# Second image on ScalarE's DMA queue, second bias product ahead of pair 1's keys, fewer operations between keys and key products on ScalarE, pair 3 normalised by GpSimd

## The chip, the cores and the metric

One Trainium2 chip, all 8 of its cores. Each core runs the same program on one of the eight images; nothing is exchanged between cores. The metric is device time in microseconds of the slowest core, as the median of three executions.

## The reference

Each image has 256 channels and 32 x 32 pixels, which are 1024 tokens of 256 values. In float32:

```python
x = x + conv(_ln_c(x))                 # linear attention, 8 heads of 32
    # Q, K = elu(w x + b) + 1 ; V = (wv x + bv) / L
    # KV = K^T V ; Z = 1 / (Q . sum(K) + eps) ; out = wo (Q KV Z L) + bo
t = tokens(x)
t = t + ffn(_ln_t(t))                  # 8 experts, each a 256 x 256 matrix
    # gate = softmax(x Wg + bg) - 0.25 sigmoid(x Wt + bt), kept where >= 0, divided by its sum
    # result = sum over e of weight_e * (x W_e + b_e)
```

## The kernel before

The 1024 tokens are 8 tiles of 128, handled as 4 pairs. All engines have programs written out by hand, one list of calls for each; the order of the calls is the order of the work, and semaphores join the lists. DMAs are issued by SyncE (SP) in `load_projection`, `load_image` (L247, channel-major `x_in`), `load_tokens` (L250, token-major `x_tok`) and so on, and one by ScalarE (the bias rows, L439).

**Front part (to about 34 us).** TensorE warms up (L937, L940), forms the first keys (`project_first_keys`), a mean over rows of the key weights (`weight_means`, L953), spreads the bias rows over the partitions (`spread_biases`, L946, two products: key and query biases, then output and gate biases), and projects keys for pairs 1 to 3 and queries (`project_keys`, `project_queries`, L925). `add_keys` (L984) accumulates n1 (normalised tokens) times k_o (mapped keys) over all tiles. Then `sum_keys` (L990), `form_kv` (L997), `form_mix` (L1006), `turn_queries` (L1021), `attend`, `turn_tokens` (L1048) and `gate`. VectorE takes the statistics of each pair of token tiles (`input_stats`, L651 and L654), centres the first keys (L666), adds biases (`keys_out` L677, `queries_in` L689), maps them (`keys_map` L682, `queries_map` L694), makes denominators (L701 to L726), the low parts of expert weights (`experts_low`, L645) and of the mixing matrix (`mix_low`, L749), and `residual` (L743). ScalarE normalises (`normalise`, L484), takes exponentials (L491, L495), makes the high parts of expert weights (`experts_high`, L473), copies the accumulated products out (`products_out`, L505) and prepares output weights and biases (L453, L459, L463, L467, L468). GpSimd (POOL) turns statistics into scale and shift (`scale_input`, L314 to L319), adds the output bias to the tokens (`add_bias`, L332), and shares `experts_low` (L338) and `dot_queries` (L345).

**Expert weights.** Eight pieces, numbered 0 to 7. ScalarE makes `we_hi` piece by piece in that order; VectorE makes `we_lo` of pieces 0, 2 and 4, GpSimd that of 1, 3, 5, 6 and 7. Each waits for its `we_hi`:

```python
gp.wait_ge(we_hi_set, n + 1)
gp.tensor_tensor(we_lo[:, k, cols], we_raw[:, k, cols], f32(we_hi[:, k, cols]), ALU.subtract)
```

**Steady part (34 to 89 us).** For each tile TensorE multiplies by all experts' weights in three float32r passes (`step`), VectorE and ScalarE weigh and add.

Two waits matter below: the first `residual` waits for `attend(0)`, for `x_res` and, through `mean1`, for `output_bias`; VectorE's `dot_queries(0)` (L701) waits for `sum_keys`.

Of the kernel before, what the change touches and what calls it, by code (L numbers as in the profile page):

```python
# [13 lines left out]
C, SIDE = 256, 32  # L14
# [52 lines left out]
def build(nc, x_cm, x_tm, wk, wq, wv, wv_last, wo, b_rows, w_gated, b_exp, out):  # L67
    ctx = ExitStack()
    with ctx:
# [6 lines left out]
        def sem(name):  # L76
            return ctx.enter_context(nc.semaphore(name))
# [132 lines left out]
        sums1_set, stats1_set, var1_set, rstd1_set = sem("sums1_set"), sem("stats1_set"), sem("var1_set"), sem("rstd1_set")  # L210
        shift1_set, mean1_set, n1_set, x_res_set = sem("shift1_set"), sem("mean1_set"), sem("n1_set"), sem("x_res_set")
        k_projected, k_t_set, k_exp_set, k_set = sem("k_projected"), sem("k_t_set"), sem("k_exp_set"), sem("k_set")
        centre_out, k_centred = sem("centre_out"), sem("k_centred")
# [31 lines left out]
        def _(sp):  # L245
            def load_image(p):
                sp.dma_start(x_in[:, p].rearrange("p k l -> p (k l)"), x_cm[p]).then_inc(cm_loaded[p], 16)  # L247
# [15 lines left out]
            load_tokens(0)  # L263
            load_image(1)
            load_image(2)
# [21 lines left out]
        def _(gp):  # L287
# [24 lines left out]
            def scale_input(p):  # L312
# [5 lines left out]
                for t in (2 * p, 2 * p + 1):  # L318
                    gp.tensor_scalar(shift1[:, t:t + 1], stats1[:, t, 0:1], rstd1[:, t:t + 1], -1.0,  # L319
                                     ALU.mult, ALU.mult).then_inc(shift1_set, 1)  # L320

            def value_weights():
# [93 lines left out]

            scale_input(0)
            scale_input(1)
            add_bias(0)
            scale_input(2)  # L420
            scale_input(3)
            add_bias(1)
            value_weights()
# [14 lines left out]
        def _(act):  # L438
            act.dma_start(b_pad[B_ROW:B_ROW + 1, :], b_rows).then_inc(ld_b, 16)  # L439

            def projection_biases():
# [124 lines left out]
            def step(s):  # L566
# [9 lines left out]
                if s < TILES - 1:  # L576
                    scale_pair(s)
                if s > 0:
                    bias_out(s - 1)
# [7 lines left out]
            key_centres()  # L587
            projection_biases()
            normalise(0)
            keys_exp(0)  # L590
            other_biases()
            normalise(1)
            output_bias()
            keys_exp(1)
            biases_high()
            normalise(2)
            keys_exp(2)
            normalise(3)
            keys_exp(3)
            queries_exp(0)  # L600
            experts_high(0)
            experts_high(1)
            experts_high(2)
            queries_exp(1)
            experts_high(3)
            experts_high(4)
            output_weight_means()
            products_out()
            output_weights()
            key_sums_out()  # L610
            experts_high(5)
            mix_out()
# [14 lines left out]
        def _(dve):  # L627
# [260 lines left out]
            keys_map(1)  # L888
            input_means()
            keys_out(2)  # L890
# [8 lines left out]
            experts_low(2)  # L899
            experts_low(4)  # L900
            dot_queries(0)
            mask_kv()
            denominator_sums(0)
            invert_denominators(0)
            scale_queries(0)
            denominator_sums(1)
            queries_in(2)
            invert_denominators(1)
            mix_low()
            residual(0)  # L910
            tokens_low(0)
# [10 lines left out]
        def _(pe):  # L922
# [54 lines left out]
            def add_keys(p):  # L977
                if p == 0:
                    pe.wait_ge(const_set, ROW_CONSTS)
                pe.wait_ge(n1_set, 2 * p + 2)  # L980
                pe.wait_ge(k_set, p + 1)
# [178 lines left out]
            project_first_keys(1)  # L1160
            spread_biases(p_bkq, slice(0, 2 * C))
            project_keys(1)
            spread_biases(p_bog, slice(2 * C, B_COLS))
            project_keys(2)
# [81 lines left out]
```

## Time and profile before

| what | us |
|---|---|
| median of three executions | 94.06 (93.84 to 94.18) |
| the profiled execution, its own time | 94.02 |
| its span, core 6 (the slowest) | 92.2 |
| spans of the eight cores | 91.4 to 92.2 |
| PE busy | 87.6 (95%) |
| DVE busy | 70.9 (77%) |
| POOL busy | 59.0 (64%) |
| ACT busy | 45.1 (49%) |

The span runs from the first to the last instruction of a core; the execution's own time has 1.8 us more around it. PE is TensorE's matmuls, PEld its weight loads, DVE VectorE, ACT ScalarE, SP SyncE. Times in rows are us from the start of the span on that core. The granted TensorE clock of the cores is 0.994 to 1.000.

### The profile page before, as it was taken

To read this page: it belongs to the slowest core of one execution; us is meant where nothing else is said; L and a number is where in the kernel's file an instruction comes from. 1 tells how busy PE (TensorE), PEld (TensorE's weight loads), DVE (VectorE), ACT (ScalarE), POOL (GpSimd) and SP (SyncE) were. 2 spreads that over 40 slices of the span, in tenths; PEclk is the share of its full clock that TensorE was granted. 3 is DMA by queue.
4 is the path that set the end of the run, shared out by engine and by line. 5 is a ranking of instruction groups with operands and counts; after the bars stand their busy time and mean duration, and the time that the engine had idled before them with its cause. 6 is when DMAs were issued, how large, how long until landed. Compare 5 with 4: busy or idle time off the path is not lost.

```text
span 92.2 us, 1718 instructions; the slowest of 8 cores (91.4 to 92.2 us)
## 1 busy us (share of the span) xinstructions
PE 87.6 (95%) x474; PEld 75.6 (82%) x474; DVE 70.9 (77%) x230; ACT 45.1 (49%) x133; POOL 59.0 (64%) x122
## 2 busy tenths in 40 slices
PE   6999999999979999999999999999999999999960
PEld 6977878888768778898888889889889789788850
DVE  1107399999998869989798889785886775888880
ACT  0002975999977866540745172265184264372200
POOL 6701529896827989730569999699928638649600
PEclk9999999999999999999999999999999999999998
DMA  2979999993000000000000100101000101001011
GB/s 31 294 165 305 313 282 241 296 329 125 0 4 14 0 0 0 0 0 7 0 0 0 57 0 0 57 4 64 0 0 16 41 0 56 0 0 64 0 60 57
DMA packets 4235, 6.64 MB, mean 72 GB/s; under 512 B 417, under 2 KB 1665, under 8 KB 4226
## 3 DMA queue, kind: packets, MB, share of 16 engines
q1 hardware_dynamic: 4224, 6.53, 23.8%
q8 instruction: 4, 0.07, 0.3%
q14 instruction: 5, 0.04, 0.2%
q10 hardware_dynamic: 2, 0.00, 0.0%
HBM read 5.49 MB, written 1.05 MB: 71 GB/s over the span
## 4 chain that ended last, share of the span: by engine, by line
PE 76%; ACT 8%; DVE 6%; POOL 4%; issue 2%; DVEq 0%; POOLq 0%
PE bank L925 61%; PE bank L940 3%; ACT we_hi L473 3%; ACT n L484 2%; DVE acc_last L858 2%; PE bank L1048 2%; PE bank L1021 2%; POOL rstd L316 2%; POOL x_res L332 1%; PE bank L937 1%; ACT k_e L491 1%; POOL shift L319 1%; PE bank L1115 1%; PE bank L997 1%; DVE bank L677 1%
## 5 line engine op out<-in xcount | busy, mean ns | idle before, releaser
L925 PE MATMUL bank<-we_hi,n_hi 128*128 128x512 f32 (+2 forms) x82 | 22.7, 358 | 0.0
L925 PE MATMUL bank<-we_hi,n_lo 128*128 128x512 f32 (+2 forms) x82 | 21.7, 346 | 0.0
L925 PE MATMUL bank<-we_lo,n_hi 128*128 128x512 f32 (+2 forms) x82 | 21.7, 345 | 0.0
L925 PEld LDWEIGHTS bank<-we_hi,n_lo 128*128 128x128 f32 x82 | 14.1, 188 | 2.2 <-DVE n_lo L759 0.2
L925 PEld LDWEIGHTS bank<-we_lo,n_hi 128*128 128x128 f32 x82 | 14.2, 188 | 2.0
L806 DVE SCALAR_TENSOR_TENSOR acc<-bank,w_scale,acc 128x256 f32<-128x256 f32 x28 | 13.5, 481 | 0.8 <-PE bank L925 0.3
L925 PEld LDWEIGHTS bank<-we_hi,n_hi 128*128 128x128 f32 x82 | 13.2, 189 | 1.0
L526 ACT ACTIVATE square<-x 128x256 f32<-128x256 f32 x8 | 3.3, 418 | 12.8 <-DVE x L743 12.8
L388 POOL TENSOR_TENSOR triple<-bias_sum,x_in 128x256 f32<-128x256 f32 x7 | 5.2, 738 | 5.2 <-ACT x_in L564 5.1
L338 POOL TENSOR_TENSOR we_lo<-we_raw,we_hi 128x512 fp32r<-128x512 f32 (+1 forms) x5 | 7.2, 1438 | 1.3 <-ACT we_hi L473 1.2
L531 ACT ACTIVATE n_hi<-bank 128x256 fp32r<-128x256 f32 x8 | 3.1, 384 | 9.6 <-PE bank L1048 9.4
L925 PE MATMUL bank<-q_w,x_in 128*128 128x256 f32 x32 | 7.7, 379 | 0.0
L984 PE MATMUL bank<-k_o,n 128*128 128x256 f32 x32 | 7.2, 379 | 0.0
L984 PEld LDWEIGHTS bank<-k_o,n 128*128 128x128 f32 x32 | 6.1, 190 | 0.8
L925 PEld LDWEIGHTS bank<-q_w,x_in 128*128 128x128 f32 x32 | 5.9, 190 | 0.7
L376 POOL TENSOR_TENSOR pair_sum<-x_in 128x256 f32<-128x256 f32 x7 | 5.2, 736 | 1.2 <-ACT x_in L547 1.2
L393 POOL TENSOR_TENSOR y<-acc,triple 128x256 f32<-128x256 f32 x7 | 5.2, 736 | 1.0
L925 PE MATMUL bank<-k_w,x_in 128*128 128x256 f32 x24 | 5.7, 379 | 0.0
L314 POOL TENSOR_SCALAR var<-stats 128x2 f32<-128x2 f32 x4 | 0.8, 212 | 7.3 <-DVE stats L654 7.2
L479 ACT ACT_TABLE_LOAD x1 | 1.3, 1283 | 8.7 <-DVE stats L654 8.7
L925 PEld LDWEIGHTS bank<-k_w,x_in 128*128 128x128 f32 x24 | 4.6, 190 | 1.1 <-issue 0.4
L345 POOL TENSOR_TENSOR q_dot<-q_o,k_sum 128x512 f32<-128x512 f32 x3 | 3.8, 1281 | 2.5 <-ACT k_sum L500 2.3
(137 smaller groups left out, 201.2 us busy)
## 6 DMA issues: line engine op xcount, KB each, us to landing
we_raw<-in_w_gated SPq DMA_DIRECT2D x3, 512.0 KB, 11.7
x_in<-in_x_cm SPq DMA_DIRECT2D x4, 256.0 KB, 6.3
x_tok<-in_x_tm SPq DMA_DIRECT2D x4, 256.0 KB, 7.2
out_x<-y SPq DMA_DIRECT2D x8, 128.0 KB, 1.9
we_raw<-in_w_gated SPq DMA_DIRECT2D x1, 522.0 KB, 9.2
wkq_t<-in_wk SPq DMA_DIRECT2D x1, 256.0 KB, 2.7
wkq_t<-in_wq SPq DMA_DIRECT2D x1, 256.0 KB, 7.7
wv_t<-in_wv SPq DMA_DIRECT2D x1, 256.0 KB, 7.7
```

The source lines that it names most:

```text
L338: gp.tensor_tensor(we_lo[:, k, cols], we_raw[:, k, cols], f32(we_hi[:, k, cols]), ALU.subtract).then_inc(we_lo_gp, 1)
L345: gp.tensor_tensor(q_dot[:, p % 2], q_o[:, pair(p)], k_sum[:, :].unsqueeze(1).to_broadcast([P, 2, C]), ALU.mult).then_inc(q_dot_gp, 1)
L376: gp.tensor_tensor(pair_sum[:, :], scaled[:, t % 2, 0], scaled[:, t % 2, 1], ALU.add).then_inc(pair_set, 1)
L388: gp.tensor_tensor(triple[:, :], bias_sum[:, :], b_term[:, t % 2], ALU.add).then_inc(triple_set, 1)
L393: gp.tensor_tensor(y[:, t], acc[:, t % 2], triple[:, :], ALU.add).then_inc(y_set, 1)
L473: act.activation(we_hi[:, k, padded(GROUPS[g])], we_raw[:, k, padded(GROUPS[g])], ACT.Copy).then_inc(we_hi_set, 1)
L526: act.activation(square[:, :], x2[:, i], ACT.Square, accum_out=power[:, i:i + 1]).then_inc(power_set, 1)
L531: act.activation(flat(n2_hi[:, t % 2]), p_tn[:, 0:C], ACT.Copy).then_inc(n2_hi_set, 1)
L806: dve.scalar_tensor_tensor(acc[:, i], psum, w_scale[:, i, e:e + 1], acc[:, i] if base is None else base, ALU.mult, ALU.add).then_inc(acc_s ...
L925: m = pe.matmul(to, a, b, start=first and n == 0, stop=last and n == len(terms) - 1)
L940: pe.matmul(p_kv[:, 0:P], f32(varied[:, :]), f32(varied[:, :]), start=True, stop=True)
L984: last = pe.matmul(xk_banks[c][:, 0:C], n1[:, t, half(c)], k_o[:, t], start=t == 0, stop=t == TILES - 1)
```

## The change

Five things are done. Image 1 is no longer issued by SP between tokens 0 and image 2, but by ACT right behind the bias rows. TensorE's second bias product stands ahead of pair 1's keys, and ScalarE copies its result (`other_biases`) before it normalises pair 0. ScalarE loses `normalise(3)`, which GpSimd does after `scale_input(3)` with a semaphore of its own, `n1_gp`; it makes `output_bias` and `biases_high` and piece 4 of the experts later, and piece 3 before `queries_exp(1)`. VectorE makes `input_means` just before `residual(0)` and its piece 4 after `scale_queries(0)`. GpSimd adds the bias to pairs 0 and 1 one place earlier each.

```diff
@@ SyncE
             load_tokens(0)
-            load_image(1)
             load_image(2)
@@ GpSimd
+            def normalise(p):
+                gp.wait_ge(shift1_set, 2 * p + 2)
+                for t in (2 * p, 2 * p + 1):
+                    gp.tensor_scalar(n1[:, t, 0:C - 1], x_tok[:, t, 0:C - 1], rstd1[:, t:t + 1], shift1[:, t:t + 1],
+                                     ALU.mult, ALU.add).then_inc(n1_gp, 1)
...
             scale_input(0)
+            add_bias(0)
             scale_input(1)
-            add_bias(0)
+            add_bias(1)
             scale_input(2)
             scale_input(3)
-            add_bias(1)
+            normalise(3)
             value_weights()
@@ ScalarE
             act.dma_start(b_pad[B_ROW:B_ROW + 1, :], b_rows).then_inc(ld_b, 16)
+            act.dma_start(flat(x_in[:, 1]), x_cm[1]).then_inc(cm_loaded[1], 16)
...
                     scale_pair(s)
+                if s == 0:
+                    biases_high()
...
             projection_biases()
+            other_biases()
             normalise(0)
             keys_exp(0)
-            other_biases()
             normalise(1)
-            output_bias()
             keys_exp(1)
-            biases_high()
             normalise(2)
             keys_exp(2)
-            normalise(3)
             keys_exp(3)
             queries_exp(0)
             experts_high(0)
             experts_high(1)
             experts_high(2)
+            experts_high(3)
             queries_exp(1)
-            experts_high(3)
-            experts_high(4)
             output_weight_means()
             products_out()
             output_weights()
             key_sums_out()
+            experts_high(4)
+            output_bias()
             experts_high(5)
@@ VectorE
             keys_map(1)
-            input_means()
             keys_out(2)
...
             experts_low(2)
-            experts_low(4)
             dot_queries(0)
             mask_kv()
             denominator_sums(0)
             invert_denominators(0)
             scale_queries(0)
+            experts_low(4)
             denominator_sums(1)
             queries_in(2)
             invert_denominators(1)
             mix_low()
+            input_means()
             residual(0)
@@ TensorE
-                pe.wait_ge(n1_set, 2 * p + 2)
+                if p == PAIRS - 1:
+                    pe.wait_ge(n1_gp, 2)
+                else:
+                    pe.wait_ge(n1_set, 2 * p + 2)
...
             spread_biases(p_bkq, slice(0, 2 * C))
+            spread_biases(p_bog, slice(2 * C, B_COLS))
             project_keys(1)
-            spread_biases(p_bog, slice(2 * C, B_COLS))
             project_keys(2)
```

VectorE of the kernel before, from the low part of expert piece 0 (`we_lo`) to the first residual:

```order
L645 TENSOR_TENSOR we_lo<-we_raw,we_hi 128x522
L694 SCALAR_TENSOR_TENSOR q_o<-q_e,bank 128x512
L645 TENSOR_TENSOR we_lo<-we_raw,we_hi 128x512 x2
L701 TENSOR_TENSOR q_dot<-q_o,bank 128x512
L733 TENSOR_TENSOR kv<-bank,mask 128x256
L715 TENSOR_REDUCE bank<-q_dot 128x16
L719 TENSOR_SCALAR den_e<-bank 128x16
L722 RECIPROCAL z<-den_e 128x16
L726 TENSOR_TENSOR qz<-q_o,z 128x512
L715 TENSOR_REDUCE bank<-q_dot 128x16
```

Pieces 2 and 4 are made together, ahead of the first product of queries and key sums. The same stretch of VectorE in the changed kernel:

```order
L653 TENSOR_TENSOR we_lo<-we_raw,we_hi 128x522
L702 SCALAR_TENSOR_TENSOR q_o<-q_e,bank 128x512
L653 TENSOR_TENSOR we_lo<-we_raw,we_hi 128x512
L709 TENSOR_TENSOR q_dot<-q_o,bank 128x512
L741 TENSOR_TENSOR kv<-bank,mask 128x256
L723 TENSOR_REDUCE bank<-q_dot 128x16
L727 TENSOR_SCALAR den_e<-bank 128x16
L730 RECIPROCAL z<-den_e 128x16
L734 TENSOR_TENSOR qz<-q_o,z 128x512
L653 TENSOR_TENSOR we_lo<-we_raw,we_hi 128x512
L723 TENSOR_REDUCE bank<-q_dot 128x16
```

Piece 4 now stands right behind `qz`. ScalarE of the kernel before, from the exponential of the first queries to the mixing matrix:

```order
L495 ACTIVATE q_e<-bank,neg_one 128x512
L473 ACTIVATE we_hi<-we_raw 128x522 x2
L473 ACTIVATE we_hi<-we_raw 128x512
L495 ACTIVATE q_e<-bank,neg_one 128x512
L473 ACTIVATE we_hi<-we_raw 128x512 x2
L453 ACTIVATE wo_c<-wo_raw 128x256 x2
L505 ACTIVATE xk<-bank 128x256 x2
L459 ACTIVATE wo_c<-wo_raw,wo_c 128x256 x2
L500 ACTIVATE k_sum<-bank 128x256
L473 ACTIVATE we_hi<-we_raw 128x512
L510 ACTIVATE mix<-bank 128x258 x2
```

Five pieces stand ahead of the copies of the key products (`xk`). ScalarE of the changed kernel, the same stretch:

```order
L503 ACTIVATE q_e<-bank,neg_one 128x512
L481 ACTIVATE we_hi<-we_raw 128x522 x2
L481 ACTIVATE we_hi<-we_raw 128x512 x2
L503 ACTIVATE q_e<-bank,neg_one 128x512
L461 ACTIVATE wo_c<-wo_raw 128x256 x2
L513 ACTIVATE xk<-bank 128x256 x2
L467 ACTIVATE wo_c<-wo_raw,wo_c 128x256 x2
L508 ACTIVATE k_sum<-bank 128x256
L481 ACTIVATE we_hi<-we_raw 128x512
L471 ACTIVATE bo_copy,bo_mean<-b_og 128x256
L481 ACTIVATE we_hi<-we_raw 128x512
L518 ACTIVATE mix<-bank 128x258 x2
```

Four pieces stand ahead of `xk`; piece 4 and the copy of the output bias stand between `k_sum` and `mix`.

## Rows read from the trace of the kernel before

**Rows 1.** Spans and clocks: core, span, mean granted TensorE clock.
```profile
core 3: 92.2 us, clock 1.000
core 6: 92.2 us, clock 0.997
```
**Rows 2.** Timeline, PE, core 6: start, us, engine, line, operation, count, [idle before].
```profile
20.14 5.34 PE L984 MATMUL bank<-k_o,n 128*128 128x256 f32 x24
26.17 0.70 PE L990 MATMUL bank<-xk,last_row 128*128 128x256 f32 x2 [0.69 <-ACT xk L505]
...
34.42 0.55 PE L925 MATMUL bank<-we_hi,n_hi 128*128 128x266 f32 x2
```
**Rows 3.** Timeline, DVE, core 6, first statistics to first residual.
```profile
7.77 0.74 DVE L651 BATCH_NORM_STATS2 sums<-x_tok 128x6 f32<-128x256 f32 x2
...
18.99 0.88 DVE L677 SCALAR_TENSOR_TENSOR bank<-bank,rstd,b_kq 128x256 f32<-128x256 f32 x2 [0.23 <-POOL rstd L316]
...
23.20 1.55 DVE L645 TENSOR_TENSOR we_lo<-we_raw,we_hi 128x522 fp32r<-128x522 f32 x1
...
25.27 1.17 DVE L645 TENSOR_TENSOR we_lo<-we_raw,we_hi 128x512 fp32r<-128x512 f32 x1
26.36 0.68 DVE L645 TENSOR_TENSOR we_lo<-we_raw,we_hi 128x512 fp32r<-128x512 f32 x1
26.98 0.69 DVE L701 TENSOR_TENSOR q_dot<-q_o,bank 128x512 f32<-128x512 f32 x1
...
29.36 0.69 DVE L726 TENSOR_TENSOR qz<-q_o,z 128x512 f32<-128x512 f32 x1
...
31.99 0.98 DVE L749 TENSOR_TENSOR mix_lo<-mix,mix_hi 128x516 fp32r<-128x516 f32 x1 [0.20 <-ACT mix_hi L520]
32.89 0.47 DVE L743 SCALAR_TENSOR_TENSOR x<-bank,mean,x_res 128x256 f32<-128x256 f32 x1
```
**Rows 4.** Timeline, DVE, core 3: first statistics, first residual.
```profile
7.91 0.75 DVE L651 BATCH_NORM_STATS2 sums<-x_tok 128x6 f32<-128x256 f32 x2 [0.67 <-DMA x_tok<-in_x_tm]
...
33.05 0.47 DVE L743 SCALAR_TENSOR_TENSOR x<-bank,mean,x_res 128x256 f32<-128x256 f32 x1
```
**Rows 5.** Timeline, POOL, core 6.
```profile
19.44 1.28 POOL L332 TENSOR_TENSOR x_res<-x_tok,b_og 128x512 f32<-128x512 f32 x1
...
22.89 1.30 POOL L338 TENSOR_TENSOR we_lo<-we_raw,we_hi 128x522 fp32r<-128x522 f32 x1 [0.79 <-ACT we_hi L473]
...
28.16 1.27 POOL L345 TENSOR_TENSOR q_dot<-q_o,k_sum 128x512 f32<-128x512 f32 x1 [2.27 <-ACT k_sum L500]
29.39 1.80 POOL L338 TENSOR_TENSOR we_lo<-we_raw,we_hi 128x512 fp32r<-128x512 f32 x1
31.14 1.27 POOL L338 TENSOR_TENSOR we_lo<-we_raw,we_hi 128x512 fp32r<-128x512 f32 x1
32.55 1.55 POOL L338 TENSOR_TENSOR we_lo<-we_raw,we_hi 128x512 fp32r<-128x512 f32 x1
```
**Rows 6.** Timeline, ACT, core 6.
```profile
21.66 1.68 ACT L473 ACTIVATE we_hi<-we_raw 128x522 fp32r<-128x522 f32 x3
...
27.70 0.38 ACT L500 ACTIVATE k_sum<-bank 128x256 f32<-128x256 f32 x1 [0.52 <-DVE q_dot L701]
...
44.10 0.42 ACT L526 ACTIVATE square<-x 128x256 f32<-128x256 f32 x1 [3.85 <-DVE x L743]
```
**Rows 7.** Timeline, SP's issues of image 0, tokens 0 and image 1.
```profile
1.15 0.42 SPq L247 DMA_DIRECT2D x_in<-in_x_cm  x1
...
1.62 0.42 SPq L250 DMA_DIRECT2D x_tok<-in_x_tm  x1
...
2.09 0.43 SPq L247 DMA_DIRECT2D x_in<-in_x_cm  x1
```
**Rows 8.** Core 3: issue to landing of image 0, tokens 0, image 1, in that order.
```profile
DMA to landing us min/median/max: 2.8/2.8/2.8
...
DMA to landing us min/median/max: 6.3/6.3/6.3
...
DMA to landing us min/median/max: 6.8/6.8/6.8
```

More of the change, by code:

```diff
@@ L211, in build @@
         shift1_set, mean1_set, n1_set, x_res_set = sem("shift1_set"), sem("mean1_set"), sem("n1_set"), sem("x_res_set")
+        n1_gp = sem("n1_gp")
         k_projected, k_t_set, k_exp_set, k_set = sem("k_projected"), sem("k_t_set"), sem("k_exp_set"), sem("k_set")
```

## The prediction
> **What bounds the kernel now.** I read the spans first. The two slowest cores, 3 and 6, take 92.2 us at a granted clock of 0.997 to 1.000 [rows 1], so the clock explains nothing. TensorE's timeline comes next. The 24 products of L984 start at 20.14, 0.2155 us apart, and would leave TensorE free at 25.3; the next product, L990, starts at 26.17 because ScalarE's copies of the key products (xk) come late [rows 2]. This 0.85 us is the one plain hole in TensorE's list after the loads, and the change aims at it. But a hole is worth only what its followers give on. So I read VectorE's timeline from its first statistics to the first residual. On core 6 they start at 7.77 and 32.89, 25.12 us apart, with 0.23 and 0.20 us of idle time in the rows behind 18.99 [rows 3]; on core 3 at 7.91 and 33.05, 25.14 apart [rows 4]. The two cores have different loads and the same distance: this is a chain of VectorE's own work. Behind the residual comes the first gate product at 34.42 [rows 2], 1.53 later, and the rest. From the residual to the end of the span it is 59.3 us on core 6 and 59.1 on core 3 [rows 1, 3, 4]. So the time is the start of the first statistics plus 25.1 plus 59.2. TensorE's hole lies inside the 25.1, where VectorE is not waiting for it: when L990 ran, VectorE was making low parts of expert weights until 27.04 and began its dependent product at 26.98 [rows 3].
>
> **Two durations that depend on a neighbour.** VectorE's low part of a piece takes 0.68 alone, but 1.55 when it starts at 23.20 inside GpSimd's 22.89 to 24.19, and ends 0.56 after that. mix_low starts at 31.99 inside GpSimd's 31.14 to 32.41 and again ends 0.56 later, at 32.97 [rows 3, 5]. The other way round, GpSimd's low part takes 1.27 alone and 1.80 when it starts at 29.39 beside VectorE's qz (29.36 to 30.05); it ends 1.14 after qz [rows 3, 5]. So of two such instructions with both inputs in SBUF the later one waits for the whole of the earlier one. The Trainium skill says so too ("SBUF — State Buffer", section "Who interferes with whom"): VectorE with two SBUF inputs and GpSimd reading SBUF contend for a shared port, and whoever starts first has it for the whole instruction. The trace agrees, with 1.55 against 0.68. Who gets the port when one engine issues twice in a row and the other waits is shown by no row before, and the change makes that case.
>
> **The change part by part.**
>
> *Image 1 on ScalarE's queue.* On core 3 the three loads are issued at 1.15, 1.62 and 2.09 [rows 7] and land 2.8, 6.3 and 6.8 later [rows 8]: at 4.0, 7.9 and 8.9. Its statistics started at 7.91 after 0.67 of idle time for tokens 0 [rows 4], so there every delay of tokens 0 counts in full. Image 1 is now started beside image 0 and tokens 0 instead of behind them. If all its bytes pass first, tokens 0 lands when four loads are through, which was 8.9: +1.0. If image 1 takes only time that nobody used, nothing. A gain is excluded, since tokens 0 is issued no earlier than 1.62. I take +0.45, about the middle, as image 1 and tokens 0 are issued at about the same time and each should give up half. The Trainium skill's rule ("DMA: Bandwidth & Descriptors", section "Issuing engines are not separate DMA queues") speaks against this part: DMAs of several issuers run on the same 16 engines and interleave, so a second issuer saves issue time alone; by it the upper bound would come in full, 0.55 more. What image 1 gives TensorE (it no longer stalls for it) is hidden, because the chain is VectorE's.
>
> *Second bias product and other_biases earlier, GpSimd's add_bias one place earlier each.* Work in the same lists, before 18.99. There VectorE waits for GpSimd's rstd [rows 3], and GpSimd's list ahead of it holds one add_bias of 1.28 [rows 5] between the same scale_inputs as before (pair 1's in place of pair 0's). Nothing; if a copy of 0.38 (priced by L500 [rows 6]) reached the chain, 0.3.
>
> *normalise(3) on GpSimd.* 2 x 255 elements with one input; add_bias has 512 elements with two inputs in 1.28 [rows 5], an upper bound, and stood in this very place (19.44). So it ends by 20.7 and what follows on GpSimd does not move. TensorE needs it for the last 8 of the 24 products, at 23.6 [rows 2]: 2.9 us of cover. Cost nothing; it would have to take over three times as long.
>
> *ScalarE relieved.* The last two products of pair 3 end at 25.3; with normalise(3), output_bias, biases_high and one piece of 0.56 (1.68 for three [rows 6]) gone ahead of it, ScalarE has xk ready by then. TensorE's 0.85 goes. biases_high now runs behind 40.3, in an idle stretch of 3.85 us before 44.10 [rows 6]: nothing.
>
> *VectorE and GpSimd from 22.6 on.* With ScalarE ahead, GpSimd's piece 1 starts at about 22.6 instead of 22.89 and VectorE's piece 0 ends at about 24.45 instead of 24.75; piece 3 and piece 2 follow in the same way and piece 2 ends at 26.1. Piece 4 is no longer there, so the product that started at 26.98 starts at 26.05, and qz at 28.43 instead of 29.36, to 29.12. Also k_sum comes at 26.75 instead of 27.70 [rows 6] and GpSimd's q_dot (1.27 [rows 5]) ends at 28.46. ScalarE makes k_sum 0.38, piece 4 0.56, output_bias about 0.5, piece 5 0.56 and is done at about 28.6. Then GpSimd asks for its piece 5 while qz has the port. VectorE's piece 4 asks at 29.04. I hold that the one who has waited longer gets it: GpSimd to 29.12 + 1.14 = 30.26, VectorE's piece 4 to 30.26 + 0.56 = 30.82. From the end of qz at 30.05 to the start of mix_low at 31.99, less 0.20 idle, it was 1.74 [rows 3]; so mix_low asks at 32.56. GpSimd's piece 6 ends at 30.82 + 1.14 = 31.96 and piece 7, right behind, at 33.18, so mix_low ends at 33.74. input_means now stands behind it; it is a row of 8 values, which I put at 0.13 (nothing to 0.2). The residual starts at about 33.8 instead of 32.89: +0.90. So moving piece 4 gains 0.9 at 26 us and gives back twice that at 29.
>
> **Sum**, against the profiled execution's own time of 94.02 (span 92.2; the median of three is 94.06, the same within what can be told): 94.02 + 0.45 + 0.90 = 95.4. A measurement of this kernel can tell about 0.3%, 0.28 us, from no change.
>
> **The rivals.**
>
> *VectorE keeps the port* from qz to piece 4, image 1 costs 0.45. Piece 4 is made from 29.04 to 29.72, mix_low asks at 31.46, GpSimd's pieces 5 and 6 end at 30.86 and 32.08, mix_low at 32.64, the residual starts at 32.69: -0.20. Time 94.02 + 0.45 - 0.20 = 94.3. For it: instructions of one engine overlap by 0.08, so piece 4 is there before qz ends. Against: GpSimd would have waited 0.4 by then.
>
> *The faster side: GpSimd asks too late.* If ScalarE is over 0.4 later at piece 5 than I reckon (done after 29.0 instead of 28.6), VectorE's piece 4 gets the port uncontested, and if GpSimd's later pieces also slip past mix_low, this takes 0.68 instead of 0.98. With tokens 0 undelayed, which core 6 allows if it is the slowest, the chain gains 0.20 + 0.30: 93.5; with half of it, 93.8. For it: the order of requests at 28.6 and 29.04 is close, and rows of several engines stand behind it.
>
> *TensorE is the bound after all:* the whole 0.85 comes back, 93.2. Against it the equal distances 25.12 and 25.14 on cores whose TensorE lists started differently.
>
> *Image 1 in full:* tokens 0 lands on the slowest core where image 1 did, +1.0: 94.02 + 1.0 + 0.90 = 95.9. This is the rule of the DMA page, worked out from core 3's landings.
>
> **How the numbers follow.** Forecast 95.4, chance 0.40. Port kept by VectorE, 94.3: 0.20. GpSimd too late, 93.5 to 93.8: 0.22. TensorE the bound, 93.2: 0.05. Image 1 in full, 95.9: 0.13. The range from 93.5 to 96.0 leaves out the 0.05 at 93.2, and some of the case in full and of the lower cases' edges. Faster by over 0.3% (below 93.74): 0.05 and 0.15 of the 0.22, together 0.20. Within 0.3%: 0.07 of these and 0.08 of the case at 94.3, together 0.15. Slower: 0.65. The slower cases hold most of it, from 94.3 to 96.0.
>
> **What would show it.** In the profile of the changed kernel the wait of L990's successor for xk is gone. The distance from the first statistics to the first residual, 25.12 now, shows the chain's part: about 26.0 by the forecast, 24.9 if VectorE keeps the port. VectorE's low part behind qz takes about 1.75 by the forecast, 0.68 by the rival. The start of the first statistics on the slowest cores shows the load's part: 8.3 by the forecast, 8.9 in full, 7.9 if image 1 costs nothing. The stretch from the residual to the end must stay at 59.2; if it shrinks, or the distance falls below 24.5, my account of the bound is wrong.

## The result, and the profile after

The changed kernel takes 100.75 us (median of 6 runs, 99.66 to 107.55) against 94.12 us (93.84 to 95.27) of the kernel before on the same chip: 1.066 times, 95% interval 1.059 to 1.073. The forecast was 95.4 with a range to 96.0, so the sign was right and the size was missed by a factor of nearly five. Two of the six executions, 107.55 and 100.90, fell in a slower state that the chip shows at times, and the ratio leaves them out. The profiled execution took 100.59. Its spans, core by core, with the granted TensorE clock:

```profile
core 0: 98.3 us, clock 0.965
core 1: 98.8 us, clock 0.978
core 2: 92.9 us, clock 1.000
...
core 5: 96.3 us, clock 0.996
```

Before, all spans lay within 0.8 us, 91.4 to 92.2; now 5.9 us lie between core 2 and core 1. A longer list of work would make all cores slower by the same amount. Something that differs from core to core was added, and the slowest core pays the most of it. The chain of waits of core 1 up to 14 us says where to look:

```profile
1.16 5.75 DMA x_in<-in_x_cm
6.91 0.14 issue
7.05 2.04 PE bank L933 x4
9.09 0.85 PE bank L961 x2
```

(Images 0 to 3 are the four parts of 256 KB in which a core loads its own image; tokens 0 to 3 are the same values laid out by tokens.) The start is **image 0**, the load in front of image 1. It took 5.75 us, where it landed 2.8 after its issue before on core 3 [rows 8] and 3.5 on core 6. Nobody touched its issue (1.16, before 1.15 [rows 7]). TensorE, core 1, behind its warm-up:

```profile
7.05 2.04 PE L933 MATMUL bank<-wkq_t,x_in 128*128 128x256 f32 x4 [2.11 <-DMA x_in<-in_x_cm]
8.88 1.06 PE L961 MATMUL bank<-w_pair,cen_n 128*128 128x256 f32 x2
```

The same products on core 6 before:

```profile
4.81 1.82 PE L925 MATMUL bank<-wkq_t,x_in 128*128 128x256 f32 x4
6.46 0.59 PE L953 MATMUL bank<-w_pair,cen_n 128*128 128x256 f32 x2
```

Two things are to be seen. TensorE is idle for 2.11 us behind its warm-up, and then it is slow: two products of the weight mean take 1.06 where the same two took 0.59 in the kernel before. Core 0 has the granted clock of such a stretch in its windows (start and end, length, busy time and count of PE, PEld, DVE, ACT and POOL, granted clock, DMA share, GB/s): 0.50, the lower level of 1.2 GHz.

```profile
8.00:10.50 2.50, 2.50 (x7) 1.96 (x7) 0.00 (x0) 0.00 (x0) 0.00 (x0) 0.50 1.00 294
```

On core 0 the same two products take 1.06 as well. Core 1's clock records begin only at 12.6, and its windows ahead of that print 1.00; there the length of the products tells the clock. Not every core that waits gets the low clock. Core 5 first and core 6 second, of the changed kernel, start their first keys within 0.06 of each other:

```profile
7.21 2.05 PE L933 MATMUL bank<-wkq_t,x_in 128*128 128x256 f32 x4 [2.27 <-DMA x_in<-in_x_cm]
```
```profile
7.15 1.10 PE L933 MATMUL bank<-wkq_t,x_in 128*128 128x256 f32 x4 [2.21 <-DMA x_in<-in_x_cm]
```

The first statistics start 3.61 behind this on core 5 and 2.24 on core 6. So the low clock costs 1.4 at the start, on five of the eight cores (0, 1, 4, 5 and 7).

VectorE of core 1 in that stretch, and behind it the row of the kernel before (core 6) that stands right ahead of [rows 3] and that the prediction passed over:

```profile
9.98 0.76 DVE L643 TENSOR_TENSOR k_w<-bank,wkq_t 128x256 f32<-128x256 f32 x2 [5.52 <-PE bank L961]
10.65 0.74 DVE L659 BATCH_NORM_STATS2 sums<-x_tok 128x6 f32<-128x256 f32 x2
```
```profile
7.10 0.76 DVE L635 TENSOR_TENSOR k_w<-bank,wkq_t 128x256 f32<-128x256 f32 x2 [3.26 <-PE bank L953]
```

The first statistics stand in VectorE's list behind `k_w`, which waits for TensorE's weight mean, which stands behind the first keys, which wait for image 0. On core 6 they never waited for tokens 0. On core 1 they now start at 10.65, 2.88 later than the 7.77 of core 6 before. Of this, 2.24 is the later start of the first keys (7.05 for 4.81) and 0.64 the clock; on core 6 before the first four products took 1.82, so it had paid a part of the price already.

The middle part, VectorE and GpSimd of core 6 (it has the common length of this part; [rows 3, 5] answer to it):

```profile
27.65 0.69 DVE L709 TENSOR_TENSOR q_dot<-q_o,bank 128x512 f32<-128x512 f32 x1
...
30.19 0.69 DVE L734 TENSOR_TENSOR qz<-q_o,z 128x512 f32<-128x512 f32 x1
30.80 1.77 DVE L653 TENSOR_TENSOR we_lo<-we_raw,we_hi 128x512 fp32r<-128x512 f32 x1
...
34.23 1.24 DVE L757 TENSOR_TENSOR mix_lo<-mix,mix_hi 128x516 fp32r<-128x516 f32 x1
35.40 0.22 DVE L667 TENSOR_SCALAR mean<-stats,bo_mean 128x8 f32<-128x8 f32 x1
35.75 0.48 DVE L751 SCALAR_TENSOR_TENSOR x<-bank,mean,x_res 128x256 f32<-128x256 f32 x1
```
```profile
28.83 1.27 POOL L351 TENSOR_TENSOR q_dot<-q_o,k_sum 128x512 f32<-128x512 f32 x1 [1.71 <-ACT k_sum L508]
30.26 4.66 POOL L344 TENSOR_TENSOR we_lo<-we_raw,we_hi 128x512 fp32r<-128x512 f32 x3 [0.16 <-ACT we_hi L481]
```

From the first statistics (9.39 on this core) to `q_dot` it is 18.26, before 19.21: the hole ahead of the key sums is gone and piece 4 no longer stands there. Piece 4 behind `qz` takes 1.77 instead of 0.68, `mix_low` 1.24 instead of 0.98, and the residual starts 26.36 behind the first statistics instead of 25.12. GpSimd's first piece in that row asked at 30.26, when `qz` had the port, and got it before VectorE's piece 4, which was asked for at 30.80.

What lies behind it, TensorE of core 1, and its windows:

```profile
38.65 0.44 PE L1059 MATMUL bank<-ident,x 128*128 128x128 f32 x2 [2.01 <-DVE w_row L753]
```
```profile
40.00:43.00 3.00, 3.00 (x11) 2.61 (x11) 2.86 (x12) 1.73 (x7) 2.37 (x5) 0.50 0.00 0
44.00:97.00 53.00, 51.88 (x311) 45.20 (x309) 42.53 (x151) 22.14 (x81) 33.99 (x69) 1.00 0.06 19
```

TensorE has no work for 2.0 us ahead of `turn_tokens(0)`, and at 40 to 43 us its granted clock is at 0.50 again, in the middle of uninterrupted work. The sum for the slowest core, against core 6 before:

| stretch | before, core 6 | after, core 1 | more |
|---|---|---|---|
| start of the span to first statistics | 7.77 | 10.65 | 2.88 |
| first statistics to first residual | 25.12 | 27.46 | 2.34 |
| first residual to end of span | 59.3 | 60.7 | 1.4 |
| span | 92.2 | 98.8 | 6.6 |

Of the 2.34 in the middle, 1.24 is what the other seven cores show (26.34 to 26.36); 1.10 is core 1's own. It stands ahead of `q_dot`, which starts 19.36 behind the first statistics there, for 18.26 on core 6, and waits for the key sums. TensorE was at the low clock until 12.6 there: its four bias products take 2.05, on core 6 1.47.

```profile
30.01 0.69 DVE L709 TENSOR_TENSOR q_dot<-q_o,bank 128x512 f32<-128x512 f32 x1 [0.98 <-PE bank L1001]
```

### The profile page after: what moved, and what is told of

The parts are those of the page before. It is cut to its first block, busy times and chain, and to the rows that moved or that the text cites. A ratio compares the mean times of both kernels' runs of the same rounds, so it can differ in the third digit from the quotient of the medians.

```text
span 98.8 us, 1718 instructions; the slowest of 8 cores (92.9 to 98.8 us)
## 1 busy us (share of the span) xinstructions
PE 91.0 (92%) x474; PEld 78.2 (79%) x474; DVE 72.3 (73%) x230; ACT 44.2 (45%) x131; POOL 60.8 (62%) x124
## 3 DMA queue, kind: packets, MB, share of 16 engines
q1 hardware_dynamic: 4080, 6.27, 20.5%
## 4 chain that ended last, share of the span: by engine, by line
PE 79%; DVE 10%; DMA 6%; issue 1%; SPq 0%; DVEq 0%
PE bank L933 63%; PE bank L995 7%; DMA x_in<-in_x_cm 6%; DVE acc_last L866 2%; PE bank L1059 2%; PE bank L954 2%; DVE we_lo L653 2%; PE bank L1032 1%; DVE bank L723 1%; PE bank L961 1%; DVE mix_lo L757 1%; PE bank L1126 1%; PE bank L1008 1%; DVE bank L697 1%; PE bank L1114 1%
## 5 line engine op out<-in xcount | busy, mean ns | idle before, releaser
L933 PE MATMUL bank<-we_hi,n_hi 128*128 128x512 f32 (+2 forms) x82 | 23.3, 366 | 0.0
L933 PE MATMUL bank<-we_lo,n_hi 128*128 128x512 f32 (+2 forms) x82 | 22.3, 354 | 0.0
L933 PE MATMUL bank<-we_hi,n_lo 128*128 128x512 f32 (+2 forms) x82 | 22.2, 353 | 0.0
L933 PEld LDWEIGHTS bank<-we_hi,n_lo 128*128 128x128 f32 x82 | 14.6, 195 | 2.3 <-DVE n_lo L767 0.2
L933 PEld LDWEIGHTS bank<-we_lo,n_hi 128*128 128x128 f32 x82 | 14.7, 195 | 2.1
L814 DVE SCALAR_TENSOR_TENSOR acc<-bank,w_scale,acc 128x256 f32<-128x256 f32 x28 | 13.5, 481 | 0.8 <-PE bank L933 0.3
L344 POOL TENSOR_TENSOR we_lo<-we_raw,we_hi 128x512 fp32r<-128x512 f32 (+1 forms) x5 | 7.7, 1553 | 0.7 <-ACT we_hi L481 0.7
L933 PE MATMUL bank<-wkq_t,x_in 128*128 128x256 f32 x8 | 4.0, 650 | 2.1 <-DMA x_in<-in_x_cm 2.1
L338 POOL TENSOR_TENSOR x_res<-x_tok,b_og 128x512 f32<-128x512 f32 x4 | 5.1, 1279 | 1.2 <-ACT b_og L455 1.2
```

The costliest lines, as they stand in the source:

```text
L338: gp.tensor_tensor(x_res[:, pair(p)], x_tok[:, pair(p)], b_o.unsqueeze(1).to_broadcast([P, 2, C]), ALU.add).then_inc(x_res_set, 1)
L814: dve.scalar_tensor_tensor(acc[:, i], psum, w_scale[:, i, e:e + 1], acc[:, i] if base is None else base, ALU.mult, ALU.add).then_inc(acc_s ...
L933: m = pe.matmul(to, a, b, start=first and n == 0, stop=last and n == len(terms) - 1)
```

## Experiments

**Theory A**: three costs. Image 1's packets, on a second queue, travel beside image 0's and delay it by about 2.4 us; TensorE idles and begins at the low clock. Piece 4 behind `qz` loses the port to GpSimd. And the idle time that this makes ahead of the tokens' turn lets the clock fall on some cores. **Theory B**: image 1's place is worth the half microsecond of tokens 0 that the prediction gave it, and the rest of the change is to blame. Twelve kernels, on three chips, each beside the kernel before on its own chip. A kernel is called by the number of its experiment. Each expectation words A and B afresh, for the part that it tests.

**First chip.** Here the kernel before took 96.0 us: TensorE is granted 0.81 to 0.82 in the middle of the front part of kernels 1, 3 and 4 (in kernel 2 only from 18 to 20.5 on), as in this window of the first one,

```profile
15.00:27.00 12.00, 12.00 (x48) 10.18 (x47) 10.37 (x22) 8.31 (x18) 9.10 (x15) 0.82 0.49 160
```

so TensorE bounds that part more than on the chip of the result: `q_dot` waits 0.5 to 2.7 for the key sums in all four. No trace of the kernel before was taken there. The distances from first statistics to first residual are 25.8 to 29.8, and both they and the times lie above what Theory A (in kernels 3 and 4 the port theory) expected, in all four. So the four tell the direction and not the size; two of them were run again on another chip.

*1. The changed kernel with image 1 back on SP.*

```diff
             load_tokens(0)
+            load_image(1)
             load_image(2)
...
-            act.dma_start(flat(x_in[:, 1]), x_cm[1]).then_inc(cm_loaded[1], 16)
```

> The changed kernel with one part undone: image 1 is issued by SP between tokens 0 and image 2 again. Theory A (two parts: image 1 beside image 0 delays the loads and cools TensorE's clock, and piece 4 behind qz lengthens VectorE's chain): image 0 lands at 4.0 to 5.0 again, the first statistics start at 7.9 at most, the distance from them to the first residual stays at 26.36, TensorE still idles over 2 us before turn_tokens(0). Spans 93 to 94.5 without a fall of the granted clock there, 0.8 to 1.5 more with it; time 95 to 96.5. Theory B (the load is innocent, the whole loss is the idle stretch before turn_tokens(0) and the clock behind it): about 100, as the changed kernel.

99.37 against 96.0, 1.032 (1.023 to 1.040). Image 0 lands at 4.1 to 4.8 again and the first statistics start at 7.05 to 7.86, but the clock falls to half for 3.4 us at 37 to 38 us on two cores.

*2. The kernel before with image 1 on ScalarE's queue.* The same two lines the other way round.

> The kernel before with one part done: image 1 is issued by ScalarE behind the bias rows, nothing else. Theory A: image 0 lands at 5.0 to 7.5, first statistics start at 7.5 to 11, distance 25.12 (more where the granted clock is still low at the first keys), no fall of the clock at 36 to 43; slowest span 95 to 96.5, time 97 to 98.5. Theory B: image 0 as before or a little later, time 94 to 94.5.

99.75, 1.032 (1.023 to 1.041). Image 0 lands at 5.2 to 6.8, the first statistics start at 7.5 to 10.1. So each half of the change costs by itself.

*3. The first kernel with piece 4 back ahead of `dot_queries(0)`* (and ScalarE's piece 4 ahead of `output_weight_means`).

```diff
             experts_low(2)
+            experts_low(4)
             dot_queries(0)
...
             scale_queries(0)
-            experts_low(4)
             denominator_sums(1)
```

> The kernel of e1 with piece 4 of the expert weights back in its old place on VectorE, ahead of the first product of queries and key sums, and ScalarE's piece 4 ahead of the output weights as before. Port theory (piece 4 behind qz lets GpSimd's piece 5 in between, then mix_low is blocked too): distance from first statistics to first residual 25.0 to 25.4 (0.2 to 0.3 of it from input_means, now just ahead of the residual), VectorE's piece 4 takes 0.68, TensorE idles under 0.5 before turn_tokens(0), no fall of the clock; time 94.0 to 94.5. Rival (the distance grew by output_bias and input_means or by GpSimd's normalise(3)): distance stays over 26, time 95 or more.

97.60, 1.015 (1.007 to 1.022), with no fall of the clock. That is 1.8 better than the first kernel, but not the kernel before. `input_means` takes 1.23 to 1.25 here.

*4. The first kernel with piece 4 behind `residual(0)`* (same removal, `+ experts_low(4)` between `residual(0)` and `tokens_low(0)`).

> The kernel of e1 with VectorE's piece 4 behind residual(0), where it waited 0.9 us for n_hi. Port theory: qz ends about 20.8 + 0.7 behind the first statistics, mix_low is requested 1.8 later, distance to the first residual 24.0 to 24.6, TensorE's wait for xk is gone and its idle time before turn_tokens(0) small: the 0.85 us shows at last, time 93.0 to 93.6. Rival (TensorE or ScalarE's mix_high is the next bound at the same place as before): distance 25.0 or more, time 94.

97.68, 1.014 (1.005 to 1.023). Kernels 3 and 4 both lose something just ahead of the residual. VectorE in this one, core 3:

```profile
33.82 1.24 DVE L667 TENSOR_SCALAR mean<-stats,bo_mean 128x8 f32<-128x8 f32 x1
35.19 0.48 DVE L751 SCALAR_TENSOR_TENSOR x<-bank,mean,x_res 128x256 f32<-128x256 f32 x1
```

`input_means`, 8 values a row, takes 1.24 us. GpSimd's pieces 5 to 7 run from 30.36 to 35.03 there, and it ends 0.03 after them. The prediction had put it at 0.13.

**Second chip** (the kernel before takes 94.28).

*5. The kernel before once more, for its trace.*

> The kernel before unchanged, so that the other three kernels of this call have a trace of it from the same chip. Both theories: time within 0.3% of the kernel before; distance from the first statistics to the first residual 25.1 if TensorE's clock stays at full speed there, longer by some us if the chip grants 0.81 at 13 to 28 us as it did on the chip of the first four experiments; image 0 lands at 4 to 5 us.

93.95. Distance from the first statistics to the first residual 25.11 to 25.15 on six cores (25.45 and 25.55 on cores 0 and 1), residual to end 59.1 to 59.4, image 0 at 4.2 to 4.9.

*6. Piece 4 alone: the kernel before with it behind `scale_queries(0)`.*

```diff
             experts_low(2)
-            experts_low(4)
             dot_queries(0)
...
             scale_queries(0)
+            experts_low(4)
             denominator_sums(1)
```

> The kernel before with one thing changed: VectorE's piece 4 of the expert weights behind scale_queries(0) instead of ahead of dot_queries(0). Theory A (GpSimd's piece 5, waiting behind qz, gets the port before VectorE's piece 4): VectorE's product of queries and key sums starts no earlier or up to 0.6 earlier, piece 4 takes 1.7 to 1.8 where it took 0.68, mix_low waits for a piece of GpSimd as well; the distance from the first statistics to the first residual grows by 1.0 to 1.8, time 1.010 to 1.020. Theory B (VectorE keeps the port, the place is free): piece 4 takes 0.68 and the distance stays within 0.3, time 0.997 to 1.003.

The profiled executions are compared, without an interval: 95.77 against 93.95 of kernel 5, the slowest spans 93.9 and 92.1. The distance is 26.79 to 26.82 on all eight cores, +1.68. VectorE, core 0:

```profile
26.60 0.69 DVE L701 TENSOR_TENSOR q_dot<-q_o,bank 128x512 f32<-128x512 f32 x1 [0.54 <-PE bank L990]
...
28.97 0.69 DVE L726 TENSOR_TENSOR qz<-q_o,z 128x512 f32<-128x512 f32 x1
29.58 1.76 DVE L645 TENSOR_TENSOR we_lo<-we_raw,we_hi 128x512 fp32r<-128x512 f32 x1
...
33.01 1.24 DVE L749 TENSOR_TENSOR mix_lo<-mix,mix_hi 128x516 fp32r<-128x516 f32 x1
```

Theory A's numbers. The first row shows something else as well: with piece 4 away, `q_dot` starts no earlier. It waits 0.54 for the key sums. VectorE and TensorE bound this place together, and relieving VectorE alone gives nothing. That relieving TensorE alone gives nothing either is read from the kernel before, where `q_dot` waits for nothing [rows 3]; no kernel tested it.

*7. The fourth kernel with `input_means` and `output_bias` at their old places.*

```diff
             normalise(1)
+            output_bias()
             keys_exp(1)
...
             key_sums_out()
             experts_high(4)
-            output_bias()
...
             keys_map(1)
+            input_means()
             keys_out(2)
...
             mix_low()
-            input_means()
             residual(0)
```

> The changed kernel with image 1 back on SP, VectorE's piece 4 behind the first residual, and input_means with the output_bias that it needs back at the places they had before. In the fifth experiment (the same but for input_means and output_bias) input_means took 1.24 us for 128x8 values while GpSimd's piece 7 ran, ahead of the residual. Theory A (VectorE's small operation waits for GpSimd's whole piece): the distance from the first statistics to the first residual is 1.0 to 1.3 shorter than in the fifth experiment, time 0.985 to 1.005 of the kernel before against 1.014. Theory B (input_means is 0.13 to 0.22 of work wherever it stands): 0.2 shorter, time 1.012.

(The fifth experiment of this text is kernel 4.)

93.31 against 94.28: **0.990 (0.986 to 0.994), faster than both kernels**. The distance is 24.16 to 24.27 on seven cores (24.62 on core 7), 0.95 shorter than before. VectorE, core 3, and GpSimd beside it:

```profile
25.83 0.69 DVE L709 TENSOR_TENSOR q_dot<-q_o,bank 128x512 f32<-128x512 f32 x1
...
30.84 0.98 DVE L757 TENSOR_TENSOR mix_lo<-mix,mix_hi 128x516 fp32r<-128x516 f32 x1 [0.20 <-ACT mix_hi L528]
31.75 0.47 DVE L751 SCALAR_TENSOR_TENSOR x<-bank,mean,x_res 128x256 f32<-128x256 f32 x1
...
32.21 1.30 DVE L653 TENSOR_TENSOR we_lo<-we_raw,we_hi 128x512 fp32r<-128x512 f32 x1
```
```profile
28.24 4.72 POOL L345 TENSOR_TENSOR we_lo<-we_raw,we_hi 128x512 fp32r<-128x512 f32 x3
```

Here the shorter list of ScalarE and the shorter list of VectorE pay together: `q_dot` starts 18.25 after the first statistics (7.58 on this core) and nothing behind it takes longer. Piece 4 still meets GpSimd (1.30), but behind the residual, where ScalarE's part of tile 0 covers most of it: the residual to end is 59.4 to 59.5, 0.1 to 0.3 more than before.

*8. Image 1 on ScalarE's queue, issued only once image 0 has landed* (the second kernel with one line more).

```diff
+            act.wait_ge(cm_loaded[0], 16)
             act.dma_start(flat(x_in[:, 1]), x_cm[1]).then_inc(cm_loaded[1], 16)
```

> The kernel before with image 1 on ScalarE's queue as in the second experiment, but ScalarE waits for image 0 to land before it issues it. Theory A (image 1's packets beside image 0's push image 0 behind the pause of all DMA engines at 4.6 to 5.3 us): image 0 lands at 4.0 to 5.0 again, TensorE starts its first products as early as in the kernel before, first statistics at 7.0 to 8.0, time within 1% of the kernel before (0.99 to 1.01), against 1.032 of the second experiment. Theory B (a queue of its own for image 1 costs in itself, or ScalarE's issue of it does): the time stays at about 1.03 and image 0's landing has nothing to do with it.

100.58, 1.065 (1.060 to 1.071). The part of Theory A that was to be tested held, its time did not. Image 0 lands at 4.1 to 4.9 and the first statistics start at 6.8 to 7.9, as before, so it is image 1's packets beside it that delay image 0. But image 1, issued at about 4.5, lands at 12.0 to 12.9. TensorE, core 3:

```profile
13.06 3.38 PE L926 MATMUL bank<-k_w,x_in 128*128 128x256 f32 x8 [4.67 <-DMA x_in<-in_x_cm]
```
```profile
12.60:15.90 3.30, 2.84 (x7) 2.31 (x8) 1.98 (x8) 0.11 (x1) 1.49 (x4) 0.50 0.97 258
```

I had not counted what SP issues meanwhile. The load landed 7.7 to 8.8 after its issue, and its own queue did not lift it past the packets that were already under way. The wait also cost the clock: the eight products behind it take 3.38, for 1.89 of core 6 before, at a granted clock of 0.50.

**Third chip** (the kernel before takes 94.21).

*9. Image 1 alone again* (kernel 2).

> The kernel of the second experiment once more (the kernel before with image 1 on ScalarE's queue from the start), for a chip that does not grant 0.81 at 13 to 28 us. Theory A (image 1's packets delay image 0 by about 2.4 us, the first statistics start as much later, TensorE's first products run at the low clock, and the rest of the front keeps its length): first statistics at 9 to 11 instead of 6.9 to 7.9, distance to the first residual 25.1 to 26.3, residual to end 59.2, time 1.025 to 1.04. Theory B (image 1's place costs nothing or the half microsecond of tokens 0 that the prediction had): first statistics at 8.3, time 1.005.

97.47, 1.038 (1.034 to 1.043). Image 0 lands at 6.4 to 7.25, the first statistics start at 8.75 to 11.00. Six cores keep 25.12 to 25.14 from there to the residual; cores 2 and 4 have 25.76 and 25.50, and there the clock records begin, at full clock, only at 12.6 and 12.9, later than on the others; ahead of that the length of the products tells the low clock. Core 4:

```profile
7.39 2.05 PE L925 MATMUL bank<-wkq_t,x_in 128*128 128x256 f32 x4 [2.45 <-DMA x_in<-in_x_cm]
9.23 1.06 PE L953 MATMUL bank<-w_pair,cen_n 128*128 128x256 f32 x2
```

*10. The changed kernel with image 1 on SP again* (kernel 1).

> The kernel of the first experiment once more (the changed kernel with image 1 back on SP), for a chip with a full clock. Theory A: first statistics as in the kernel before (6.9 to 7.9); distance to the first residual 26.35 on every core, 1.23 more than before; TensorE's 2.3 us of idle time ahead of turn_tokens stay, and on some cores its clock falls to half for 3.4 us there, which adds 1 to 1.6; time 1.012 to 1.03, the upper end with the clock falls. Theory B (the sum of the prediction, 0.9 for the chain and nothing behind it): distance 26.0, residual to end 59.2, time 1.009.

96.12, 1.020 of 94.21, without an interval. The distance is 26.35 to 26.37 on seven cores (26.67 on core 6). Residual to end is 59.1 to 59.2 on five cores, and 60.75, 60.92 and 60.62 on cores 2, 3 and 6, on which the clock fell. Core 3 shows its price next to the same products of core 0, where it stayed:

```profile
33.95 1.45 PE L933 MATMUL bank<-mix,q_turn 128*128 128x258 f32 x4
...
35.65 0.64 PE L933 MATMUL bank<-we_lo,n_hi 128*128 128x266 f32 x2
```
```profile
34.91 1.04 PE L933 MATMUL bank<-mix,q_turn 128*128 128x258 f32 x4
...
36.02 0.41 PE L933 MATMUL bank<-we_lo,n_hi 128*128 128x266 f32 x2
```

Both cores idled 2.01 ahead of the tokens' turn. So such an idle stretch makes a fall possible and does not make it certain; kernel 6, which idles 1.60 there, has no fall on any core, and in no kernel of the second and third chip whose distance was under 26 was there one at this place.

*11. Kernel 7 with GpSimd's piece 7 held until `mix_low` is done.*

```diff
             experts_low(6)
+            gp.wait_ge(mix_lo_set, 1)
             experts_low(7)
```

> The best kernel so far (the seventh, 0.990) with GpSimd's piece 7 waiting until mix_low is done. In that kernel mix_low takes about 1.0 because it starts inside a piece of GpSimd's. Theory A (it waits for that piece whole, and is alone otherwise): if it is piece 7 that blocks it, mix_low takes 0.68 to 0.70, the distance from the first statistics to the first residual is 0.25 to 0.3 shorter (23.9), and piece 7 is still done before TensorE needs it: 0.985 to 0.989. Theory B (piece 7, now after mix_low, runs beside the small operations behind the residual, which wait for it in turn): the distance is shorter but residual to end grows by as much or more: 0.990 to 0.996.

0.994 (0.991 to 0.997): not better than kernel 7, and a miss for Theory A. The time is in Theory B's range, but B's shorter distance did not come either. The distance stays at 24.16 to 24.19 and `mix_low` at 0.98. GpSimd, core 3, with `mix_low` at 30.25:

```profile
27.66 3.02 POOL L345 TENSOR_TENSOR we_lo<-we_raw,we_hi 128x512 fp32r<-128x512 f32 x2
31.31 1.27 POOL L345 TENSOR_TENSOR we_lo<-we_raw,we_hi 128x512 fp32r<-128x512 f32 x1 [0.63 <-DVE mix_lo L758]
```

`mix_low` starts inside piece 6, which ends at 30.68, and not inside piece 7. What was held was the wrong piece, and it then met piece 4 (1.52). On core 0 of this execution the first keys wait for image 0 until 6.13, and the span is 93.3 against 90.6 to 91.3: image 0 can land late without image 1 beside it.

*12. Kernel 7 with image 1 on ScalarE's queue.*

> The best kernel so far (0.990) with image 1 on ScalarE's queue from the start, that is the whole change except for VectorE's piece 4, input_means and output_bias. Theory A (what image 1 costs stands at the front and comes on top of everything): first statistics 2 to 3 later than with image 1 on SP, time 1.015 to 1.035, and no clock fall at 37 to 40 us as TensorE idles less there than in the changed kernel. Theory B (what the changed kernel lost came from the order at 29 to 35 us alone): 0.990 to 1.00.

96.97, 1.032 (1.028 to 1.036), 4% above kernel 7's 0.990. This kernel separates its own cores. On core 4 image 0 landed at 5.28 and the span is 91.5; on core 5 at 6.80, and it is 95.3:

```profile
core 4: 91.5 us, clock 1.000
core 5: 95.3 us, clock 0.998
```

1.5 us of landing became 3.8 of span: first statistics at 8.16 and 10.55 (+2.39), then 24.18 and 25.55 (+1.37) with TensorE's first products at the low clock on core 5. Behind the residual they are equal, 59.2.

## Why the prediction was wrong, point by point

**Image 1's term is the step that failed.** The prediction priced it at +0.45 between 0 and +1.0, from the landing of tokens 0 alone: the load behind it. Kernels 2 and 9 put it at 3.2% and 3.8%, which is 3.1 and 3.6 us. It left out three things. The load *ahead*, image 0, shares the engines as well; it landed 1.9 to 2.9 us later in kernel 9, core by core against kernel 5 (issued at 1.15, landed at 6.4 to 7.25 instead of 4.2 to 4.9). The first statistics wait for image 0 through TensorE's weight mean, on core 6 by 3.26 us of idle time; core 3's wait for tokens 0 [rows 4] was taken for the rule. And TensorE, left idle behind its warm-up, makes the first products at the lower clock on most cores: 1.06 for 0.59. So "image in full", the rival that had the right sign, had the wrong load and under a third of the size. The Trainium skill ("DMA: Bandwidth & Descriptors", section "Issuing engines are not separate DMA queues") says that DMAs of several issuers run on the same 16 engines and interleave; kernels 2, 8 and 9 agree, with image 0 at 5.2 to 7.25 beside image 1 (kernels 2 and 9) and at 4.1 to 4.9 without it (kernel 8). I applied it to the loads behind and not to the one ahead.

**What makes 2.3 us of it** is open in part. In the windows of both traces at 4.7 to 5.2 us, the changed kernel's core 1 first, core 6 before second, the loads pause:

```profile
4.70:5.20 0.50, 0.24 (x2) 0.00 (x0) 0.00 (x0) 0.00 (x0) 0.00 (x0) 1.00 0.48 29
```
```profile
4.70:5.20 0.50, 0.50 (x3) 0.42 (x2) 0.00 (x0) 0.00 (x0) 0.00 (x0) 1.00 0.00 0
```

The last column is GB/s; the stretches around it move 215 to 313. Before, image 0 was through by then; in the changed kernel its last packets stand behind the pause. But the pause lasts half a microsecond. Core 6 before from the issue of image 0 to its landing, then core 1 after over the same stretch, and from the pause to the landing:

```profile
1.15:4.65 3.50, 3.50 (x18) 3.50 (x17) 0.43 (x1) 0.00 (x0) 2.77 (x16) 1.00 0.85 215
```
```profile
1.16:6.91 5.75, 3.78 (x18) 3.48 (x17) 0.42 (x1) 0.00 (x0) 2.87 (x16) 1.00 0.81 200
5.20:6.90 1.70, 0.00 (x0) 0.00 (x0) 0.00 (x0) 0.00 (x0) 0.00 (x0) 1.00 0.90 259
```

Multiplied out, 750 KB had passed when image 0 landed before, and 1150 KB after. Of these, 440 KB passed behind the pause, which is more than a whole image. So most of the delay is time in which other loads' packets, image 1's 256 KB among them, went through. The pause is the smaller part, and no kernel moved it. It is not tied to one time either: on core 3 before, 3.70 to 4.20 moves 53 GB/s and 4.70 to 5.20 moves 217.

**The chain's term was right in mechanism and too small.** Forecast +0.90, measured +1.24 (kernel 10: 26.36 against 25.12). Its steps: `q_dot` 0.93 earlier, measured 0.95; piece 4 1.78, measured 1.77; start of `mix_low` +0.57, measured +0.62; its length 1.18, measured 1.24. The rest, 0.22, is `input_means`: from its start at 35.40 to the residual at 35.75 it is 0.35, where 0.13 was reckoned. Kernel 6 confirms the port without the rest of the change. So here the one who waits longer gets it, even if the other issues back to back; the rival "VectorE keeps the port" is out. The Trainium skill ("SBUF — State Buffer", section "Who interferes with whom") also lists `tensor_scalar` among the operations that can contend with GpSimd, under conditions on its operands; kernel 4 shows it with 8 values a row, 1.24 us.

**"A chain of VectorE's own work" was half of it.** Kernel 6 took piece 4 out of the way and got nothing, as TensorE's key sums were late (0.54). The rows before had it: the products of the key sums run until 26.87 [rows 2], and `q_dot` starts at 26.98 [rows 3]. Kernel 7 relieved both and got 0.95. The equal distances on two cores, 25.12 and 25.14, on which I had put TensorE as the bound at 5%, do not tell one bound from two that coincide.

**The stretch behind the residual** was to stay at 59.2. It did wherever the clock stood, and grew to 60.6 to 60.9 where the clock fell, behind the 2.0 us that the longer chain leaves TensorE idle. This cost was not in the sum.

**The parts put at nothing** (second bias product, `add_bias` places, `normalise(3)` on GpSimd, ScalarE's later copies) show no cost: kernel 7 holds them all but the place of `output_bias` and is 1% faster. What each does by itself was not measured.

**What stays open.** By the medians, image 1 alone costs 3.3 us (kernel 9), the rest alone 1.9 (kernel 10), the whole 6.6. The 1.4 between is of the size of one clock fall, and in the profiled run cores 0 and 1 have both the late start and the fall; that the two come together more often than by chance was not tested. Nor is it known why some cores start at the low clock, or fall to it, and others with the same wait do not.

## What to carry to other kernels

Before a load is put on a second queue, ask which load *ahead* of it will share the engines, and who waits for that one: a start moved by 2 us moves the whole kernel, and a TensorE whose warm-up ends 2 us before its work may start at the low clock. When two engines meet at one place, try relieving both before calling the gain nothing, and put what comes off there behind the next hand-over, not beside another engine's row of long instructions. Read a coincidence of two bounds from what each waits for, not from equal distances.

## What the runs showed of the hardware that I had not expected

- The loads of a core pause for about half a microsecond near the start: 0 GB/s at 4.7 to 5.2 us on core 6 before and 29 on core 1 after, 53 at 3.7 to 4.2 on core 3 before. The cause is not known.
- A load issued when image 0 had landed, behind SP's list, landed 7.7 to 8.8 us later, though nothing was ahead of it in its own queue (kernel 8).
- TensorE's granted clock fell to 0.50 for 3.4 us in the middle of full work, within 1.3 us of resuming from 2.0 us of idle time, on 3 of the 8 cores of kernel 10 and on 2 of the changed kernel; it cost 1.4 to 1.8 us. The other cores had the same idle time and no fall.
- On one chip the granted clock was 0.81 on all cores, from about 13.5 to 28 us in kernels 1, 3 and 4 and from 18 to 20.5 until 29 to 36 us in kernel 2. The kernel before took 96.0 there instead of 94.1 to 94.3.
- A VectorE operation on 8 values a row took 1.24 us beside a GpSimd piece and ended 0.03 after it, where it takes 0.22 alone.
